# Expert blocks of 128 rows in 71 steps in place of 256 rows in 39 steps

**Trace summary.** How to read it: one execution, slowest core, us unless ns; L and a number is a source line. 1 busy time by engine, 2 the same in 40 slices (tenths; PEclk the granted TensorE clock), 3 DMA queues, 4 the chain that set the end, 5 groups by cost and what they waited for, 6 DMA issues and landing times.

```text
span 1180.0 us, 31291 instructions
## 1 busy us (share of the span) xinstructions
PE 970.3 (82%) x10109; PEld 845.1 (72%) x10110; DVE 666.2 (56%) x1475; ACT 634.3 (54%) x1505; POOL 317.7 (27%) x440
## 2 busy tenths in 40 slices
PE   3777777777777777721999999999999998899997
PEld 2666666666666666611899899899989987788886
DVE  4788888888888888833423332332333332455455
ACT  3766666666666666610655555555455553544542
POOL 5334444444444444340000000000000003344452
PEclk9787888888888888755999999999999999999999
DMA  4333222233222232115211111111111113234333
GB/s 147 106 108 98 90 94 89 85 96 98 98 98 93 93 98 89 46 53 175 67 52 53 44 44 53 52 37 53 53 40 49 53 36 99 90 99 124 117 112 93
DMA packets 84089, 96.71 MB, mean 82 GB/s; under 512 B 9416, under 2 KB 77648, under 8 KB 84048
## 3 DMA queue, kind: packets, MB, share of 16 engines
q1 hardware_dynamic: 73296, 75.01, 20.0%
q0 software_dynamic: 6144, 16.79, 4.4%
q10 hardware_dynamic: 4608, 4.37, 1.1%
HBM read 60.74 MB, written 35.39 MB: 81 GB/s over the span
## 4 chain that ended last, share of the span: by engine, by line
PE 44%; DMA 4%; DVE 2%; issue 1%; SPq 1%; ACT 1%; ACTq 0%; POOL 0%; DVEq 0%; POOLq 0%
PE ps L82 14%; PE ps L84 14%; PE ps L83 14%; DMA xg<-xnt_dram 2%; PE ps L1119 2%; DMA out<-og 1%; DMA xb<-xdisp 1%; DVE og L1083 0%; SPq L882 0%; DVE cg L1080 0%; DVE cg L1075 0%; ACT a L966 0%; ACT a_h L972 0%; DMA xdisp<-zeros 0%; SPq L867 0%
## 5 line engine op out<-in xcount | busy, mean ns | idle before, releaser
L943 ACT ACTIVATE a<-ps,b_sb 128x256 f32<-128x256 f32 x312 | 130.3, 471 | 159.7 <-PE ps L84 157.2
L402 ACT ACTIVATE p<-ps,mx 128x128 f32<-128x128 f32 x512 | 142.3, 388 | 121.1 <-DVE mx L483 121.1
L82 PE MATMUL ps<-xbt_h,w_h 128*128 128x256 f16 x624 | 171.2, 274 | 3.2 <-DVE xbt_l L1035 3.2
L84 PE MATMUL ps<-xbt_h,w_l 128*128 128x256 f16 x624 | 171.1, 274 | 0.0
L83 PE MATMUL ps<-xbt_l,w_h 128*128 128x256 f16 x624 | 171.1, 274 | 0.0
L82 PE MATMUL ps<-w_h,a_h 128*128 x624 | 170.1, 273 | 0.1
L84 PE MATMUL ps<-w_h,a_l 128*128 x624 | 170.1, 273 | 0.0
L83 PE MATMUL ps<-w_l,a_h 128*128 x624 | 170.1, 273 | 0.0
L908 POOL COPY ig<-pos_all 128x1 uint32 (+1 forms) x64 | 8.7, 178 | 520.8 <-DMA ydisp<-og 453.1
L1035 DVE TENSOR_TENSOR xbt_l<-ps,xbt_h 128x512 f16<-128x512 f32 x39 | 26.9, 691 | 209.5 <-ACT xbt_h L948 209.5
L1039 DVE TENSOR_TENSOR a_l<-a,a_h 128x2048 f16<-128x2048 f32 x39 | 89.4, 2291 | 83.8 <-ACT a_h L952 83.8
(11 more groups left out here) (193 smaller groups left out, 2951.0 us busy)
## 6 DMA issues: line engine op xcount, KB each, us to landing
stage<-in_w SPq DMA_DIRECT2D x32, 512.0 KB, 3.5
xb<-xdisp SPq DMA_DIRECT2D x39, 256.0 KB, 2.6
ydisp<-og SPq DMA_DIRECT2D x39, 256.0 KB, 2.2
xs<-in_x SPq DMA_DIRECT2D x32, 128.0 KB, 2.1
cs<-in_ctx SPq DMA_DIRECT2D x32, 128.0 KB, 2.1
xr<-in_x SPq DMA_DIRECT2D x32, 128.0 KB, 2.1
x_dram<-x SPq DMA_DIRECT2D x32, 128.0 KB, 3.4
xnt_dram<-xnt SPq DMA_DIRECT2D x32, 128.0 KB, 1.7
```

Of the source, the lines that this page charges most:

```text
L82: eng.matmul(out, stationary[0], moving[0], start=start, stop=False)
L84: return eng.matmul(out, stationary[1], moving[0], start=False, stop=stop)
L402: ins = act.activation(p[par][:, n, :], ps[:, g, i * P:(i + 1) * P], ACT.Exp, bias=mx[par][:, n:n + 1])
L943: ins = act.activation(a32[:, f * R:(f + 1) * R], h_ps(f), ACT.Silu, scale=1 / WSCALE, bias=b1_sb[:, bass.ds(own_e * FB + f, 1)])
```

**Old kernel.**

| | us |
|---|---|
| median of 3 runs | 1179.92 (1179.83 to 1182.53) |
| span of the profiled execution | 1180.0 |
| TensorE matmul busy | 970.3 (82%) |
| TensorE weight load busy | 845.1 (72%) |
| VectorE busy | 666.2 (56%) |
| ScalarE busy | 634.3 (54%) |
| GpSimd busy | 317.7 (27%) |

**Computes.**

```python
def _moe_forward(x3, Wg, W1, b1, W2, b2, Ws1, bs1, Ws2, bs2):
    b, s, h = x3.shape
    x = x3.reshape(-1, h)                       # 4096 rows of 256
    T = x.shape[0]
    logits = x @ Wg
    probs = jax.nn.softmax(logits, axis=-1)
    vals, idx = jax.lax.top_k(probs, TOP_K)     # TOP_K = 2 of E = 8
    weights = vals / (jnp.sum(vals, axis=-1, keepdims=True) + EPS)
    cw = jnp.zeros((T, E), dtype=x.dtype).at[jnp.arange(T)[:, None], idx].set(weights)
    hpre = jnp.einsum('th,ehf->tef', x, W1) + b1     # F = 1024
    act = jax.nn.silu(hpre)
    y = jnp.einsum('tef,efh->teh', act, W2) + b2
    out = jnp.einsum('te,teh->th', cw, y)
    shared = jax.nn.silu(x @ Ws1 + bs1) @ Ws2 + bs2
    out = out + SHARED_SCALE * shared
    return out.reshape(b, s, h)
x = x + jnp.tanh(g_xattn[0]) * _L0_xattn_ref(_layernorm(x, axis=-1), ctx_1024, ctx_1024, ...)
x = x + jnp.tanh(g_ffn[0]) * _L0_ffn_ref(_layernorm(x, axis=-1), ...)
```

**Modification.** The expert blocks get 128 rows (`ER`), so there are 71 steps. The first product of a block has matmuls of 128 moving columns instead of 256, into PSUM tiles of half the width; the freed half gives a second pair of banks, used by alternate steps (`he_ps`), so that its matmuls wait for the evictions of two steps earlier. The second product has 24 matmuls per step instead of 48, each as before. The semaphores of the first product count two halves per step in place of four quarters. The shared expert keeps 256 rows.

```diff
+ER = P
+REGION = T + ER
+NSTEP = TOPK * T // ER + E - 1
...
-        xb = two("xb", [P, GB, D])
+        xb = two("xb", [P, D])
-        xbt = hl("xbt", [P, KB, R])
+        xbt = hl("xbt", [P, KB, ER])
...
+        def he_ps(par, f):
+            return ps[:, 2 * par + f // 4, (f % 4) * ER:(f % 4 + 1) * ER]
...
-        LO, HI = 4, 38
+        LO, HI = 4, 70
...
-                for i in range(FB // 2):
+                for i in range(2):
                     if live(b, NSTEP):
-                        act.wait_ge(h_mm, FB // 2 * b + i + 1)
-                        for f in range(2 * i, 2 * i + 2):
-                            ins = act.activation(a32[:, f * R:(f + 1) * R], h_ps(f), ACT.Silu, scale=1 / WSCALE,
+                        act.wait_ge(h_mm, 2 * b + i + 1)
+                        for f in range(4 * i, 4 * i + 4):
+                            ins = act.activation(a32[:, f * ER:(f + 1) * ER], he_ps(par, f), ACT.Silu, scale=1 / WSCALE,
                                                  bias=b1_sb[:, bass.ds(own_e * FB + f, 1)])
                         ins.then_inc(h_used, 1)
-                    if i == 2 and live(j + 1, NSTEP):
+                    if i == 1 and live(j + 1, NSTEP):
                         act.wait_ge(xbt_mm, j + 2)
                         act.activation(xbt[0][:], xbt_ps, ACT.Copy).then_inc(xbt_hi, 1)
                 if live(b, NSTEP):
-                    act.wait_ge(h_used, FB // 2 * (b + 1))
+                    act.wait_ge(h_used, 2 * (b + 1))
                     wait(act, y_mm, b - 1)
-                    act.activation(a[par][0][:], a32[:], ACT.Copy).then_inc(a_hi, 1)
+                    act.activation(a[par][0][:, 0:FB * ER], a32[:, 0:FB * ER], ACT.Copy).then_inc(a_hi, 1)
...
                     for f in range(FB):
-                        if f % 2 == 0:
-                            wait(pe, h_used, FB // 2 * (b - 1) + f // 2 + 1)
+                        if f % 4 == 0:
+                            wait(pe, h_used, 2 * (b - 2) + f // 4 + 1)
                         for k in range(KB):
-                            ins = three(pe, h_ps(f), [own_part(w, k * F + f * P, P, own_w[par]) for w in w1_hl],
+                            ins = three(pe, he_ps(par, f), [own_part(w, k * F + f * P, P, own_w[par]) for w in w1_hl],
                                         [x[:, k, :] for x in xbt], k == 0, k == KB - 1)
-                        if f % 2:
+                        if f % 4 == 3:
                             ins.then_inc(h_mm, 1)
...
-                    for i in range(GB):
-                        for k in range(KB):
-                            ins = pe.transpose(xbt_ps[:, k, i * P:(i + 1) * P], xb[1 - par][:, i, k * P:(k + 1) * P], ident[:])
+                    for k in range(KB):
+                        ins = pe.transpose(xbt_ps[:, k, :], xb[1 - par][:, k * P:(k + 1) * P], ident[:])
...
-                    for i in range(GB):
-                        for f in range(FB):
-                            at = slice((f * GB + i) * P, (f * GB + i + 1) * P)
-                            ins = three(pe, y_ps(1 - par)[:, i, :], [x[:, at] for x in a[1 - par]],
-                                        [own_part(w, f * D, D, own_w[1 - par]) for w in w2_hl], f == 0, f == FB - 1)
+                    for f in range(FB):
+                        ins = three(pe, y_ps(1 - par), [x[:, f * ER:(f + 1) * ER] for x in a[1 - par]],
+                                    [own_part(w, f * D, D, own_w[1 - par]) for w in w2_hl], f == 0, f == FB - 1)
```

More of the change, by code:

```diff
@@ L33 @@
 NG = NB // GB
-REGION = T + R
-NSTEP = TOPK * T // R + E - 1
+ER = P
+REGION = T + ER
+NSTEP = TOPK * T // ER + E - 1
 NDUMMY = E
-ROWS = E * REGION + NDUMMY * R
+ROWS = E * REGION + NDUMMY * ER
 VW = DH + 1
@@ L93, in build @@
     xdisp = nc.dram_tensor("xdisp", (ROWS, D), F32, kind="Internal").ap()
-    ydisp = nc.dram_tensor("ydisp", (NSTEP * R, D), F32, kind="Internal").ap()
+    ydisp = nc.dram_tensor("ydisp", (NSTEP * ER, D), F32, kind="Internal").ap()
     with ExitStack() as outer:
@@ L237, in attention @@
         FIRST, LO, HI, LAST = -2, 6, 30, NB + 2
-        assert NDUMMY * GB % (LO - FIRST) == 0
+        assert NDUMMY % (LO - FIRST) == 0
         QSCALE = float(DH) ** -0.5
@@ L271, in step @@
                     sp.wait_ge(const_ready, 1)
-                    each = NDUMMY * GB // (LO - FIRST)
+                    each = NDUMMY // (LO - FIRST)
                     for i in range(each * (t - FIRST), each * (t - FIRST + 1)):
@@ L776, in experts @@
         og = two("og", [P, GB, D])
-        ysb = og
+        ysb = [og[i][:, 0, :] for i in range(2)]
         yg = two("yg", [P, GB * TOPK, D])
@@ L783, in experts @@
         part = a32[:]
-        cuts = [0, E * T // R, 2 * E * T // R]
+        cuts = [0, E * T // ER, 2 * E * T // ER]
         cuts += [cuts[2] + NSTEP * E, cuts[2] + 2 * NSTEP * E]
@@ L808, in experts @@
         xg_loaded, og_loaded, y_gathered, out_stored = sems("xg_loaded"), sems("og_loaded"), sems("y_gathered"), sems("out_stored")
-        xbt_ps = ps[:, 4, :].rearrange("p (k n) -> p k n", k=KB)
+        xbt_ps = ps[:, 4, 0:KB * ER].rearrange("p (k n) -> p k n", k=KB)
+        def he_ps(par, f):
+            return ps[:, 2 * par + f // 4, (f % 4) * ER:(f % 4 + 1) * ER]
         def h_ps(f):
@@ L815, in y_ps @@
         def y_ps(par):
-            return ps[:, 5 + par, :].rearrange("p (i d) -> p i d", i=GB)
+            return ps[:, 5 + par, 0:D]
         def ys_ps(par):
@@ L827, in pad @@
         def pad(eng, e):
-            row = eng.value_load(padi[0:1, e:e + 1], min_val=0, max_val=E * REGION - R)
-            eng.dma_start(v["xdisp"][bass.ds(row, R), :].rearrange("(i p) d -> p i d", p=P),
-                          zeros[:].unsqueeze(1).to_broadcast([P, GB, D])).then_inc(padded, 16)
-        LO, HI = 4, 38
+            row = eng.value_load(padi[0:1, e:e + 1], min_val=0, max_val=E * REGION - ER)
+            eng.dma_start(v["xdisp"][bass.ds(row, ER), :], zeros[:]).then_inc(padded, 16)
+        LO, HI = 4, 70
         GLO, GHI = 4, 14
@@ L843, in _ @@
             sp.wait_ge(padded, 16 * E)
-            sp.wait_ge(v["dummy_zeroed"], 16 * NDUMMY * GB)
+            sp.wait_ge(v["dummy_zeroed"], 16 * NDUMMY)
             def step(j, par):
@@ L849, in step @@
                     wait(sp, xbt_mm, b - 1)
-                    row = sp.value_load(rowi[0:1, bass.ds(b, 1)], min_val=0, max_val=ROWS - R)
-                    sp.dma_start(xb[par][:], v["xdisp"][bass.ds(row, R), :].rearrange("(i p) d -> p i d", p=P)).then_inc(xb_loaded[par], 16)
+                    row = sp.value_load(rowi[0:1, bass.ds(b, 1)], min_val=0, max_val=ROWS - ER)
+                    sp.dma_start(xb[par][:], v["xdisp"][bass.ds(row, ER), :]).then_inc(xb_loaded[par], 16)
                 b = j - 1
@@ L854, in step @@
                     sp.wait_ge(y_ready, b + 1)
-                    sp.dma_start(v["ydisp"][bass.ds(b * R, R), :].rearrange("(i p) d -> p i d", p=P), ysb[1 - par][:]).then_inc(y_stored[1 - par], 16)
+                    sp.dma_start(v["ydisp"][bass.ds(b * ER, ER), :], ysb[1 - par]).then_inc(y_stored[1 - par], 16)
                 if isinstance(j, int) and j == 1:
@@ L890, in _ @@
             spare = (v["const_ready"], pool.alloc_register("spare_pool_b"))
-            pool.iota(fill, [[0, E], [R, T // R]], base=0, channel_multiplier=0,
+            pool.iota(fill, [[0, E], [ER, T // ER]], base=0, channel_multiplier=0,
                       allow_small_or_imprecise_dtypes=True).then_inc(pool_const, 1)
@@ L990, in _ @@
             dve.tensor_copy(padi[:], padf[:]).then_inc(pad_ready, 1)
-            then(dve.tensor_tensor(over, cnt[:].unsqueeze(2).to_broadcast([P, E, T // R]), fill, ALU.is_gt))
+            then(dve.tensor_tensor(over, cnt[:].unsqueeze(2).to_broadcast([P, E, T // ER]), fill, ALU.is_gt))
             then(dve.tensor_reduce(nblk[:], over, AX, ALU.add))
@@ L1005, in _ @@
             then(dve.tensor_scalar(rowf, own[:], float(REGION), None, ALU.mult))
-            then(dve.scalar_tensor_tensor(out=rowf, in0=begin, scalar=float(R), in1=rowf,
+            then(dve.scalar_tensor_tensor(out=rowf, in0=begin, scalar=float(ER), in1=rowf,
                                           op0=ALU.mult, op1=ALU.add))
@@ L1011, in _ @@
             dve.tensor_scalar(ownw[:], own[:], float(KB * F), None, ALU.mult).then_inc(table_ready, 1)
-            then(dve.scalar_tensor_tensor(out=shift[:], in0=first[:, 0:E], scalar=float(R), in1=exprow[:],
+            then(dve.scalar_tensor_tensor(out=shift[:], in0=first[:, 0:E], scalar=float(ER), in1=exprow[:],
                                           op0=ALU.mult, op1=ALU.subtract))
@@ L1038, in step @@
                     dve.wait_ge(a_hi, b + 1)
-                    dve.tensor_tensor(a[par][1][:], a32[:], a[par][0][:], ALU.subtract)\
+                    dve.tensor_tensor(a[par][1][:, 0:FB * ER], a32[:, 0:FB * ER], a[par][0][:, 0:FB * ER], ALU.subtract)\
                        .then_inc(a_ready, 1)
```

(6 more changed lines are left out.)

**After the run.** Slower: a run takes 8.8% more time than it did.

The kernel became slower: median 1282.74 us (1282.16 to 1286.92) against 1179.88 us (1178.79 to 1182.53), a ratio of 1.088 with a 95% interval of 1.087 to 1.090. That is 103 us more where 31 us less were forecast. The profiled execution spans 1285.2 us.

A forecast was written before the change was run, and what follows sets the result against it. TensorE was taken to bound the expert stage: 1180 us, minus 34 us for 71 steps of 5.5 us replacing 39 of 10.92 us, plus about 3 us, gave 1149 us, range 1138 to 1180.

The forecast's parts named there:

- What bounds the stage before: Expert stage before the change: TensorE bounds it, 0.109 us per 256-column matmul, 10.92 us a step, 39 steps 426 us.
- 48 matmuls of 128 columns take 2.7 us: First product of an expert step: matmuls start 0.056 us apart as in attention, so 48 take 2.7 us.
- Second product 2.62 us, transposes 0.22 us: Rest of TensorE's expert step after the change: 24 matmuls at 0.109 us take 2.62 us, two transposes 0.22 us.
- A step of 5.5 us, the stage 34 us shorter: Expert stage after the change: 71 steps of 5.5 us take 392 us against 426 us, 34 us less.
- Routing tables about 2 us longer: Routing tables, nearly twice as long on one partition: about 2 us more.
- The ring of ScalarE and VectorE fits, with 0 to 0.3 us a step allowed: Expert step: SiLU, copy to `a_h` and subtraction, 5.3 us with other work and semaphores, fit 5.5 us; allowance up to 20 us.
- the 1.98 us taken for the copy to float16: Expert stage before: copy to `a_h` read as 1.98 us, halved to 1.0 us for the smaller step.
- The way to be slower, 1287 us at 0.18: Expert stage, register-addressed weights: 128-column matmuls 0.098 us apart (weight load), step 7.5 us, kernel about 1287 us; slower 0.18.

**Why the prediction was wrong.**

The forecast was 1149 us (1138 to 1180) with a chance of 0.77 for faster; the kernel took 1282.74 us. Main cause of the measured slowdown: TensorE's instruction queue, the part of the engine that takes its instructions in order, executes register instructions itself and passes matmuls and weight loads on to the array. Each group of three matmuls carries two register additions for the weight addresses of the block's expert. Such a group takes 0.225 us of the queue, with matmuls of 128 columns as with those of 256, and with the register loads and the branch a step is 7.645 us of queue against 5.525 us of array. With addresses fixed and everything else in place the kernel took 1142.03 us, 140.7 us less; with only the additions taken out 1145.18 us.

- **What bounds the stage before: right.** TensorE's array did, at 0.109 us per matmul of 256 columns and 10.92 us a step. With the address work taken out of the kernel of 256 rows, the step stayed at 10.917 us. What was not asked is how far behind the next bound lay: a group of three took 0.327 us of the array and 0.225 us of the queue.
- **48 matmuls of 128 columns take 2.7 us: the step that failed.** The 0.056 us came from attention, where addresses need no addition. In the expert stage a group of three took 0.225 us, 3.6 us for the 16 groups, and gaps for register loads and the branch stood around them; the queue's time had no term in the sum. With fixed addresses the matmuls did start 0.056 us apart. The figure was right for the array and was carried into a stage where the array no longer sets the pace.
- **Second product 2.62 us, transposes 0.22 us: right for the array.** The second product still ran at 0.11 us per matmul. It does not let the queue get far ahead, though: its groups free 0.327 - 0.225 = 0.10 us each, 0.8 us in eight groups. The register load behind it, with its check and waits, holds the queue for about 1.1 us, and in every second step the branch and a further wait add to that.
- **A step of 5.5 us, the stage 34 us shorter: right without the address work.** The step was 5.525 us; between the two kernels with fixed addresses lay 34.5 us.
- **Routing tables about 2 us longer: about right, by one profile each.** VectorE's last instruction ahead of the expert stage started at 547.66 us in place of 545.76, and with only the additions left in at 546.88.
- **The ring of ScalarE and VectorE fits, with 0 to 0.3 us a step allowed: it fits, and the allowance was not needed.** At 5.525 us a step TensorE had no gap. In the changed kernel ScalarE waited 283.8 us for TensorE. One reading behind it was wrong: the 1.98 us taken for the copy to float16 are VectorE's idle time, and the copy took 1.91 us. Half of either is about 1.0 us, and at half the size it took 1.08.
- **The way to be slower, 1287 us at 0.18: right place and nearly the right time, wrong mechanism.** It named the register addresses as what attention does not show, but priced them by the 0.098 us of a weight load. That load was not the limit: with addresses held in registers and nothing computed in the loop the kernel took 1145.11 us. That its step of 7.5 us is near the measured 7.645 us is luck: it comes from 4.7 us for the 48 matmuls, which the queue's pace puts at 3.6 us, while the register loads and the branch, which make up the rest, had no place in it. The chance of 0.18 was small for a risk that no row of before bore on, when the array's time per matmul was about to be halved.

How the 140.7 us come about: the loop runs 66 of the 71 steps, and 66 x (7.645 - 5.525) = 140 us. With only the additions left in, a step was 6.474 us and the kernel took 1211.83 us; with only the loads left in, 5.525 us and 1145.18 us. Open is what in an addition takes the queue's time.

The Trainium skill, "TensorE: Matmul & The Clock Gate", section "Wait — 56ns, not 53.3ns?", gives 55.6 ns for 128 columns at the high clock. This case agrees where the queue is not the limit (0.056 us with fixed addresses), and the changed kernel's 0.225 us per three shows that such a figure holds for the array alone. The Trainium skill, "Advanced Engine Details and Errata", section "Sequencer Loop", says that the sequencer pushes engine instructions into a queue and executes control instructions in its microcode; the sequencer is what this text calls the instruction queue. The trace agrees in that the additions have records of their own, of 32 ns each, beside those of the matmuls.

**What to carry to other kernels.**

When a change makes the work of each instruction smaller, price the instruction stream as well as the array: count per matmul what else its queue executes (address additions, register loads, checks, branches). If addresses depend on data, a group of three matmuls with two additions needs 0.225 us here; once the array needs less than that, fewer columns bring nothing. Matmuls of 256 columns hid it: their kernel took 1176.54 us without the address work and 1179.88 us with it. So the page of the larger tiles does not show it. Look at the spacing of the queue's own records, or at a run of the smaller tiles with fixed addresses, before the tile is halved. Addresses held in registers cost nothing here (1145.11 us), but that kernel had one expert for all blocks; a correct kernel with fewer additions in a step was not built.

**What the runs showed of the hardware that was not expected.**

- A register addition lasts 32 ns in its record, but the additions start 0.1125 us apart. That holds although in the program two matmuls with their weight loads stand between one addition and the next, then one matmul with its own, in turn: the distance does not follow the number of instructions between them. The record does not show all that an addition costs the queue. The Trainium skill, "Perfetto Trace Analysis", section "Sequencer-only Instruction (DRAIN, etc)", says that the profiler reports only the execution and not fetch and decode before it. What one addition costs by itself was not measured; 48 of them made the step 0.949 us longer; the time that the array covers is not in that.
- The cost of register loads depends on what else is on the queue: 0 us a steady step with the additions gone, 1.17 us a step with them.
- A weight load that is busy for 96 to 98 ns hides behind matmuls 0.056 us apart in the expert stage too, with its address fixed or from a register.
